# Splitting the way from a ternary network to differential-attention keys into two-tile halves, and sending the first block's query and key transfers from two queues

## The chip, the cores and the metric

The kernel runs on all 8 cores of one Trainium2 chip. Two cores share a batch element: both run its whole causal part, and each keeps half of its tokens from the differential attention on. The cores exchange nothing. The metric is the device time of the slowest core in microseconds (us); lower is better.

## The reference

Four stages follow one another on `x` of 4 x 1024 tokens with 128 channels, each with a residual and a layer norm over the channels:

```python
x = LN(x + causal_transformer(x))      # 4 layers, 16 heads of 8, ALiBi mask; each with LN, attention, LN, FFN 128-512-128
x = LN(x + ternary_ffn(x))             # silu(x w1) * (x w2), gelu(h1), gelu(h2), w3; each with a scale per column
x = LN(x + differential_attention(x))  # 16 heads, q/k/v of x, no mask; x1 - lambda * x2
x = LN(x + switch_ffn(x))              # 8 experts 128-512-128, every token takes its best expert
```

The kernel computes each softmax with the row maximum taken off first, and splits each float32 query and key into three bfloat16 parts (`part1`, `part2`, `part3`), so that the score matmuls run in bfloat16 with a contraction over the parts.

## The kernel before

**Tiles and stages.** The 1024 tokens are 8 tiles of 128. In the causal part they form three blocks: block 0 with 4 tiles, blocks 1 and 2 with 2 tiles each. A `Side` (index `k`) is the token-wise work of one block between two attentions: sides 0 to 2 only normalise and project `x` for layer 0, later ones do the output projection, the FFN, and the projection for the next layer. A `Unit` is the attention of one block for a team of 4 heads; units 0 to 47 are causal, units 48 to 55 differential (48 to 51 for the first two own tiles, 52 to 55 for the other two).

**A unit.** TensorE makes scores into PSUM banks (`score`, L1202, mask L1231), VectorE reduces each bank to its maxima (`maxima`, L1632 and L1638, up to 512 columns each). `found` (L1648), `split` on GpSimd (L1077, L1079), `turn_max` (L1272) and `max_out` (L1656) turn the negated maxima into extra rows of the query buffer, which SyncE moves with the DMA `max_rows` (L1010). TensorE then makes the scores again, turned, with the maximum taken off (`turned`, L1215), ScalarE takes exp (`exp`, L1541), and TensorE multiplies by the values (`values`, L1260).

**The first block.** `x` arrives in two DMAs, tiles 0 to 3 (L905) and tiles 4 to 7 (L909). Side 0 then runs `stats` (L1698), `moments` (L1705, L1707), `root` on GpSimd (L1129), four `norm` (L1714), a turn on TensorE (L1285), a copy on ScalarE (L1492), and the projections of q and k (L1344) and v (L1355). q and k are split by ScalarE (`part1` L1523, `part2` L1530) and VectorE (`rest` L1764, `part3` L1769; on GpSimd for other blocks). `load` (L876) then moves the parts into `q_buf` and `k_buf`: per part 3, 2 and 1 DMAs for q and as many for k, so 12 DMAs per side, all from SyncE's queue. Sides 1 and 2 share buffers, so ScalarE's `part1` of side 2 waits until the transfers of side 1 have landed.

**The ternary network.** It runs in two halves (`h`) of 4 tiles: `t_turn`, `gate` and `up` (L1371), `h1` and `h2` (L1381), `w3` (L1392, two banks of 2 tiles each), then `t_scale` (L1782), `t_add` (L1789), `t_stats` (L1794), `t_moments` (L1800, L1802), `t_root` (L1146), `t_norm` (L1807), `p_turn` (L1285), `t_copy` (L1553), the projections `pk` and `pq` (L1405) and `pv` (L1413). The keys are split by `pk1` (L1574), `pk_rest` (L1812), `pk2` (L1579) and `pk3` (L1817), and moved by 6 DMAs (`keys`). While half 1 runs, the first 32 score banks of units 48 to 51, which need only the keys of half 0, are made in between. The other 96 banks need the keys of half 1.

**What sets the order.** All engines run a list that a planner (`Plan`) makes in Python when the kernel is built: it simulates the engines with a cost, a rank, a list of predecessors and, for DMAs, a time to landing per task, and takes at each free moment the ready task of lowest rank. TensorE is in order: what the planner put first is waited for. Scores and turned scores are issued as "fills" of one or two banks; two banks on opposite halves of the array's rows run side by side.

```python
at = (3.7, 6.8, 6.8)[a.blk]                       # when x of a block is taken to have landed
add("SP", ("landed", k), 0.0, (), 0, at=at)
add("SP", ("load", k, part), 0.55 * (2 * (3 - part) + (part == 0 and l > 0)),
    [(f"part{part + 1}", k, x) for x in "qk"] + exps, 1, lands=3.0)
```

Of the kernel before, what the change touches and what calls it, by code (L numbers as in the profile page):

```python
# [7 lines left out]
ALU = mybir.AluOpType  # L8
# [4 lines left out]
P = 128  # L13
# [406 lines left out]
def make_plan(units, sides):  # L420
# [34 lines left out]
    for a in sides:  # L455
        k, c, nt, W = a.index, a.chain, a.nt, a.W
        behind = [("v", a.prev.index)] if a.prev and a.prev.project is not None else []
        if a.ffn is not None:
# [4 lines left out]
            item(("turn", k), 0.22 * nt, [("normalise", g) for g in sorted({u.stack for u in team})] + behind, ("copy", k, "turn"))  # L463
# [8 lines left out]
            item(("turn_norm", k), 0.22 * nt, norm(k, "first", nt, [("add", k, "proj")]), ("copy", k, "turn_norm"))  # L472
# [17 lines left out]
        if a.project is not None:  # L490
# [15 lines left out]
            moved = [("load", a.prev.index, part) for part in range(3)] if behind2 else []  # L506
# [11 lines left out]
            for part in range(3):  # L518
                add("SP", ("load", k, part), 0.55 * (2 * (3 - part) + (part == 0 and l > 0)), [(f"part{part + 1}", k, x) for x in "qk"] + exps, 1, lands=3.0)


    def search(u, banks):

        n = u.index
        for i in banks:
            b = u.banks[i]
            masked = bool(u.diagonals("score", i))
            needs = []
            if u.causal:
                needs = [("load", into[u.layer, blk].index, part) for blk in range(u.blk + 1) for part in range(3)]  # L530
# [4 lines left out]
            add("PE", ("score", n, i), 0.012 + cols / 2400 + 0.08 * masked, needs, 9, signals=("ring_full",), takes=True,  # L535
# [4 lines left out]
    def attend(u):  # L540
# [9 lines left out]
        for i, b in enumerate(u.st):  # L550
            at = u.st0 + i
            masked = bool(u.diagonals("turned", i))
            add("PE", ("turned", n, i), 0.012 + u.seen(i) / 2400 + 0.08 * masked, [("max_rows", n)], 9, signals=("st_full",),
# [22 lines left out]
        add("PE", ("turn_out", g), 0.22 * u.nt, [("evac", g)], 2, signals=("ring_full",), takes=True)  # L576
# [19 lines left out]
    for h in range(2):  # L596
        finals = [a.index for a in sides if a.final and (a.blk == 0) == (h == 0)]
        normed = [("norm", k, "third", t) for k in finals for t in range(sides[k].nt)]
        item(("t_turn", h), 1.25, normed, ("t_copy", h, "in"), 3)
# [20 lines left out]
        add("DVE", ("t_moments", h), 0.85, [("t_stats", h, t) for t in range(HT)], 1, signals=("t_moments",) * HT + ("t_var",))  # L620
        add("POOL", ("t_root", h), 1.0, [("t_moments", h)], 0, signals=("t_rstd",))
        for t in range(HT):
# [1431 lines left out]
```

## Time and profile before

| | us |
|---|---|
| median of 3 runs | 823.56 (822.14 to 823.96) |
| the profiled execution | 822.38 |
| its span on the slowest core (core 0), from first to last instruction | 820.6 |
| spans of the other seven cores | 811.4 to 819.9 |
| TensorE busy | 747.9 (91%) |
| VectorE busy | 601.8 (73%) |
| ScalarE busy | 550.9 (67%) |

A matmul's busy time is modelled and the matmuls overlap, so a TensorE at 91% is one that seldom stands idle, not one at its peak. Times in the rows are counted from the first instruction of the core. "SPq" rows are SyncE issuing DMAs. What stands in brackets is how long the engine had been idle before, and what it had waited for.

### The profile page before, as it was taken

The page shows a single profiled execution, that of the slowest core. Times are in us where ns is not written, and L with a number is a line of the kernel's source. Part 1 is how long each engine was busy: PE and PEld are TensorE (multiplying, and loading weights), DVE is VectorE, ACT ScalarE, POOL GpSimd, SP SyncE. Part 2 cuts the span into 40 slices and gives each one's busy share as a digit, 9 for nine tenths or more (in the row PEclk, how much of TensorE's full clock was granted, in tenths as well). Part 3 has the DMA queues.
Part 4 walks back from the last instruction along what each step waited for, and adds up shares of the span by engine and source line. Part 5 has one row for each costly group of instructions (what it writes and reads, how often), then busy time and mean ns, then how long its engine had stood idle before and what let it go on. Part 6 is the DMA issues. An engine that isn't in the chain of part 4 may idle for free.

```text
span 820.6 us, 22322 instructions; the slowest of 8 cores (811.4 to 820.6 us)
## 1 busy us (share of the span) xinstructions
PE 747.9 (91%) x7832; PEld 424.0 (52%) x7832; DVE 601.8 (73%) x1472; ACT 550.9 (67%) x1059; POOL 177.9 (22%) x284
## 2 busy tenths in 40 slices
PE   4599999999989999999899999988999779998996
PEld 2354465655545555645555555543553324444996
DVE  3789889898888998878999988932162799970433
ACT  2257858879877878986877878792242117899552
POOL 1213123224313321503331531230010000201000
PEclk9769999999999999999999999998999958999999
DMA  5454312010100210100210010020112120000000
GB/s 108 123 151 151 95 28 79 3 44 4 44 2 21 66 46 3 28 18 10 79 45 2 20 53 2 9 79 6 33 41 88 52 58 3 2 2 2 1 8 7
DMA packets 38487, 33.16 MB, mean 40 GB/s; under 512 B 6896, under 2 KB 33520, under 8 KB 38128
## 3 DMA queue, kind: packets, MB, share of 16 engines
q1 hardware_dynamic: 38384, 31.74, 14.0%
q8 instruction: 70, 1.15, 0.6%
q14 instruction: 33, 0.27, 0.1%
HBM read 16.23 MB, written 0.26 MB: 20 GB/s over the span
## 4 chain that ended last, share of the span: by engine, by line
PE 67%; DVE 13%; issue 8%; ACT 7%; DMA 2%; SPq 2%; POOL 0%; POOLq 0%; ACTq 0%; DVEq 0%
PE psum L1260 17%; PE psum L1202 10%; DVE parts L1638 8%; PE psum L1215 8%; PE psum L1381 7%; ACT probs L1541 4%; PE psum L1314 4%; PE psum L1322 4%; PE psum L1231 3%; PE psum L1344 2%; PE psum L1448 2%; PE psum L1457 2%; SPq L876 2%; DVE diff_parts L1638 2%; PE psum L1285 2%
## 5 line engine op out<-in xcount | busy, mean ns | idle before, releaser
L1541 ACT ACTIVATE probs<-psum 128x512 f32<-128x512 f32 (+1 forms) x736 | 376.2, 588 | 93.2 <-PE psum L1231 48.6
L1638 DVE TENSOR_REDUCE parts<-psum 128x4 f32<-128x512 f32 (+2 forms) x640 | 362.4, 613 | 38.7 <-PE psum L1202 19.5
L1202 PE MATMUL psum<-k_buf,q_buf 64*128 64x512 bf16 (+3 forms) x896 | 196.9, 349 | 17.0 <-DVE parts L1638 3.8
L1260 PE MATMUL psum<-probs,v_aug 128*18 128x256 f32 (+3 forms) x2816 | 191.0, 385 | 8.6 <-ACT probs L1541 6.9
L1215 PE MATMUL psum<-q_buf,k_buf 64*128 64x256 bf16 (+3 forms) x1408 | 188.4, 275 | 3.2 <-DMA q_buf<-maxT 1.6
L1202 PEld LDWEIGHTS psum<-k_buf,q_buf 64*128 64x128 bf16 x896 | 61.9, 95 | 114.0 <-ACT probs L1541 35.7
L1231 PE MATMUL psum<-eye,later 64*128 64x128 bf16 (+1 forms) x1280 | 113.8, 209 | 0.0
L1260 PEld LDWEIGHTS psum<-probs,v_aug 128*18 128x18 f32 x2816 | 64.9, 97 | 73.6 <-ACT probs L1541 23.2
L1215 PEld LDWEIGHTS psum<-q_buf,k_buf 64*128 64x128 bf16 x1408 | 72.1, 94 | 53.5 <-ACT probs L1541 21.5
L1231 PEld LDWEIGHTS psum<-eye,later 64*128 64x128 bf16 x1280 | 85.2, 97 | 20.7 <-issue 2.6
L1077 POOL CAST max_bf<-neg_max 128x8 bf16<-128x8 f32 (+1 forms) x56 | 11.1, 198 | 243.5 <-DVE neg_max L1648 243.5
L1089 POOL TENSOR_TENSOR o_rec<-o_sum,minus_one 128x16 f32<-128x16 f32 (+1 forms) x14 | 50.8, 3632 | 40.0 <-DVE o_sum L1665 40.0
L1632 DVE TENSOR_REDUCE parts<-psum 128x4 f32<-128x512 f32 (+1 forms) x96 | 54.2, 594 | 7.0 <-PE psum L1231 6.8
L1638 DVE TENSOR_REDUCE diff_parts<-psum 128x4 f32<-128x512 f32 x64 | 40.2, 680 | 21.3 <-PE psum L1202 21.3
L1608 ACT ACTIVATE k_buf<-psum,eb 128x256 f32<-128x256 f32 x64 | 26.6, 473 | 23.9 <-PE psum L1448 22.3
L1322 PE MATMUL psum<-f,hid 128*128 128x128 f32 x256 | 37.7, 292 | 2.6 <-ACT hid L1498 1.2
L1314 PE MATMUL psum<-xnT,f 128*128 128x256 f32 (+1 forms) x96 | 37.3, 489 | 0.2 <-ACT xnT L1492 0.2
L1322 PEld LDWEIGHTS psum<-f,hid 128*128 128x128 f32 x256 | 32.6, 198 | 7.6 <-DVE parts L1638 4.0
L1679 DVE TENSOR_TENSOR x<-xb,psum 128x256 f32<-128x256 f32 (+1 forms) x24 | 12.1, 505 | 28.6 <-PE psum L1322 20.4
L1381 PE MATMUL psum<-probs,th 128*128 128x512 f32 x64 | 31.2, 642 | 0.0
L1129 POOL TENSOR_TENSOR rstd<-var_eps,neg_half 128x2 f32<-128x2 f32 (+1 forms) x30 | 24.3, 809 | 28.3 <-DVE var_eps L1707 24.7
L1492 ACT ACTIVATE hid<-psum,lcols 128x256 f32<-128x256 f32 (+1 forms) x48 | 25.6, 553 | 6.3 <-PE psum L1314 5.8
(156 smaller groups left out, 794.3 us busy)
## 6 DMA issues: line engine op xcount, KB each, us to landing
k_buf<-k_part SPq DMA_DIRECT2D x36, 128.0 KB, 2.4
q_buf<-q_part SPq DMA_DIRECT2D x60, 64.0 KB, 2.0
q_buf<-q_part SPq DMA_DIRECT2D x24, 128.0 KB, 2.4
k_buf<-k_part SPq DMA_DIRECT2D x48, 64.0 KB, 2.0
f<-in_layer_f SPq DMA_DIRECT2D x8, 256.0 KB, 3.4
th<-in_tern_h SPq DMA_DIRECT2D x2, 1024.0 KB, 7.2
f<-in_moe_w SPq DMA_DIRECT2D x8, 256.0 KB, 3.3
th<-in_moe_w SPq DMA_DIRECT2D x8, 256.0 KB, 3.4
```

Source lines behind the costliest of these rows:

```text
L1089: nc.gpsimd.tensor_tensor(o_rec[:, p, 0:nt], sums[:, :, :, HD], minus_one[:, 0:nt, :], ALU.pow).then_inc(A["o_step"], 1)
L1202: mm = nc.tensor.matmul(b[:, col:col + m], queries_of(u)[rows, pair, r * P:(r + 1) * P], k_buf[rows, u.layer % 2, pair, kb * HALF:kb * HAL ...
L1215: mm = nc.tensor.matmul(b[:, col:col + w], k_buf[rows, u.layer % 2, pair, j * P:(j + 1) * P], queries_of(u)[rows, pair, c0:u.W], start=beg ...
L1231: return nc.tensor.matmul(dst, later[rows, turned, part, :], ones, start=False, stop=ends)
L1260: mm = nc.tensor.matmul(bank(PV_BANK)[32 * h:32 * h + SUMS, c0:u.W], v_augs[u.layer % 2][:, j, u.team // 2 * TEAM + h, (HD + 1) * u.part:( ...
L1314: nc.tensor.matmul(dst[:, 0:a.W], f1[:, a.ffn, f * P:(f + 1) * P], turned_of(a), start=True, stop=True)\
L1322: mm = nc.tensor.matmul(dst[:, token_cols(t)], hids[a.chain][:, f, token_cols(t)], f2[:, a.ffn, f, :], start=f == 0, stop=f == FT - 1)
L1381: mm = nc.tensor.matmul(dst, w[:, i, f * P:(f + 1) * P], src[:, i, tern_cols(h)], start=i == 0, stop=i == FT - 1)
L1541: nc.scalar.activation(probs[:, at % PROBS, 0:u.seen(i)], b, ACT.Exp).then_inc(A["exp_done"], 1)
L1608: nc.scalar.activation(experts_hidden(b, n)[:, f, :], src, ACT.Gelu_apprx_tanh, bias=eb1[:, n, f:f + 1])\
L1632: taken = nc.vector.tensor_reduce(parts[:, r, h:h + 3:2, c:c + m // P], b[:, 0:2 * m].rearrange("p (h c k) -> p h c k", h=2, k=P), op=ALU. ...
L1638: taken = nc.vector.tensor_reduce(parts[:, r, h, c:c + m // P], b[:, col:col + m].rearrange("p (c k) -> p c k", k=P), op=ALU.max, axis=AX.X)
```

## The change

1. **Costs and times in the planner.** A turn of `nt` tiles is costed at 0.03 + 0.11 nt instead of 0.22 nt; the mask by its number of diagonal pieces (0.054 each) instead of 0.08; DMAs of `load` at 0.63 each with 2.4 to landing; `x` of blocks 1 and 2 is taken to land at 10.9 instead of 6.8, that of block 0 at 3.9 instead of 3.7.
2. **`load` per operand.** q and k are moved by tasks of their own, each waiting for its own part. For side 0 the three tasks for k are issued by ScalarE's queue instead of SyncE's, behind ScalarE's `part2` of k.
3. **Two tiles at a time behind the ternary network.** `t_moments`, `t_root`, `p_turn`, the copy (`p_copy`), `pk`, `pk1`, `pk_rest`, `pk2` and `pk3` run per two tiles. The DMAs of the keys stay as they are and wait for both.
4. **Late queries.** In half 1 the VectorE steps of the queries (`pq_out`), of the values (`pv_out`) and of the own tokens (`own`) come behind both `pk3`.
5. **exp's table.** A small exp of which nothing reads the result stands behind `pk2` of half 1, so that the table is loaded there.

```diff
-                at = (3.7, 6.8, 6.8)[a.blk]
+                at = (3.9, 10.9, 10.9)[a.blk]
...
-            item(("turn2", k), 0.22 * nt, norm(k, "second", nt, here) + weights + (behind if a.ffn is None else []), ("copy", k, "turn2"))
+            item(("turn2", k), 0.03 + 0.11 * nt, norm(k, "second", nt, here) + weights + (behind if a.ffn is None else []), ("copy", k, "turn2"))
...
-                add("SP", ("load", k, part), 0.55 * (2 * (3 - part) + (part == 0 and l > 0)), [(f"part{part + 1}", k, x) for x in "qk"] + exps, 1, lands=3.0)
+                for x in "qk":
+                    add("ACT" if (k, x) == (0, "k") else "SP", ("load", k, x, part), 0.63 * (3 - part + (part == 0 and l > 0 and x == "q")),
+                        [(f"part{part + 1}", k, x)] + exps + ([("part2", k, x)] if (k, x) == (0, "k") else []), 1, lands=2.4)
...
-        add("DVE", ("t_moments", h), 0.85, [("t_stats", h, t) for t in range(HT)], 1, signals=("t_moments",) * HT + ("t_var",))
...
+        for i in range(2):
+            mine = range(2 * i, 2 * i + 2)
+            add("DVE", ("t_moments", h, i), 0.4, [("t_stats", h, t) for t in mine], 1, signals=("t_moments",) * 2 + ("t_var",))
+            add("POOL", ("t_root", h, i), 0.7, [("t_moments", h, i)], 0, signals=("t_rstd",))
...
+            item(("pk", h, i), 0.44, [("p_copy", h, i)], ("pk_rest", h, i), 1)
...
+            add("DVE", ("pk3", h, i), dve_cost(2 * P), [("pk2", h, i)], 1, signals=("pk3",))
...
-        add("DVE", ("pq_out", h), 3 * dve_cost(HALF // 2) + 0.15, [("pq", h)], 1, signals=("q_step",) * 3, frees=("pq", h))
+            add("SP", ("keys", h, part), 0.72 * (3 - part), [(after, h, i) for i in range(2)] + end, 1, lands=2.4)
+        add("DVE", ("pq_out", h), 3 * dve_cost(HALF // 2) + 0.15, [("pq", h)] + last_keys, 1, signals=("q_step",) * 3, frees=("pq", h))
...
+    add("ACT", ("exp_table",), 0.2, [("pk2", 1, i) for i in range(2)], 0, table="exp")
...
+        def move_in(e, k, x_, part):
...
+            e.wait_ge(C[name], value(name, task))
+            if x_ == "q":
+                move_part(e, part, q_parts[a.chain][:, part, 0:a.W], q_bufs[a.blk], Q_PARTS, A[f"q_loaded{a.blk}"])
+            else:
+                move_part(e, part, k_parts[a.chain][:, part, 0:a.W], k_buf[:, l % 2, :, a.cols], K_PARTS, A[f"k_loaded{a.blk}"])
...
+                def exp_table():
+
+                    nc.scalar.activation(lam_exp[:, 0, :], neg_half[:, 0:HEADS // 2], ACT.Exp)
```

The planner gives nearly every engine another order from this. Three places follow.

VectorE at the start of the kernel, before: statistics (`stats`), moments and norms of side 0, with one statistics instruction of side 1 ahead of the four norms.

```order
L1698 BN_STATS stats<-x 128x6 x4
L1705 BN_AGGR mv<-stats 128x2 x4
L1707 TENSOR_SCALAR var_eps<-mv 128x4
L1698 BN_STATS stats<-x 128x6
L1714 TENSOR_SCALAR xhat<-x,mv,rstd 128x128 x4
L1698 BN_STATS stats<-x 128x6
```

VectorE there, after:

```order
L1727 BN_STATS stats<-x 128x6 x4
L1734 BN_AGGR mv<-stats 128x2 x4
L1736 TENSOR_SCALAR var_eps<-mv 128x4
L1743 TENSOR_SCALAR xhat<-x,mv,rstd 128x128 x4
L1727 BN_STATS stats<-x 128x6 x2
L1769 TENSOR_SCALAR q_0<-psum,lcols 128x512
```

The statistics of side 1 moved behind the norms of side 0.

ScalarE in the first block, before (`k_0` is the float32 key of side 0, `k_1` that of side 1):

```order
L1523 ACTIVATE k_part<-k_0 128x512
L1530 ACTIVATE q_part<-q_0 128x512
L1492 ACTIVATE xnT<-psum,lcols 128x256
L1530 ACTIVATE k_part<-k_0 128x512
L1506 ACTIVATE k_1<-psum,lcols 128x256
L1523 ACTIVATE k_part<-k_1 128x256
L1523 ACTIVATE q_part<-q_1 128x256
```

ScalarE there, after:

```order
L1546 ACTIVATE k_part<-k_0 128x512
L883 DMA k_buf<-k_part 16x8x512 x3
L1508 ACTIVATE xnT<-psum,lcols 128x256
L883 DMA k_buf<-k_part 16x8x512 x2
L1522 ACTIVATE k_1<-psum,lcols 128x256
L1539 ACTIVATE q_part<-q_1 128x256
L1539 ACTIVATE k_part<-k_1 128x256
L883 DMA k_buf<-k_part 16x8x512
L1546 ACTIVATE q_part<-q_1 128x256
```

Six DMA issues now stand among ScalarE's steps of sides 0 and 1.

VectorE from the norms of ternary half 1 on, before (`diff_parts` rows are maxima of units 48 to 51):

```order
L1807 TENSOR_SCALAR x<-x,mv,rstd 128x128 x4
L1638 TENSOR_REDUCE diff_parts<-psum 128x4 x3
L1848 TENSOR_SCALAR x_own<-x,own 128x256
L1850 SCALAR_TENSOR_TENSOR x_own<-x,own,x_own 128x256
L1638 TENSOR_REDUCE diff_parts<-psum 128x4 x3
L1812 SCALAR_TENSOR_TENSOR k_0<-psum,tcols,k_part 128x512
L1823 TENSOR_SCALAR q_0<-psum,own 128x256
L1825 SCALAR_TENSOR_TENSOR q_0<-psum,own,q_0 128x256
```

VectorE there, after, from the last two norms on:

```order
L1836 TENSOR_SCALAR x<-x,mv,rstd 128x128 x2
L1667 TENSOR_REDUCE diff_parts<-psum 128x4
L1842 SCALAR_TENSOR_TENSOR k_0<-psum,tcols,k_part 128x256
L1667 TENSOR_REDUCE diff_parts<-psum 128x4
L1848 TENSOR_TENSOR k_part<-k_0,k_part 128x256
L1667 TENSOR_REDUCE diff_parts<-psum 128x4
L1842 SCALAR_TENSOR_TENSOR k_0<-psum,tcols,k_part 128x256
L1667 TENSOR_REDUCE diff_parts<-psum 128x4
L1848 TENSOR_TENSOR k_part<-k_0,k_part 128x256
L1667 TENSOR_REDUCE diff_parts<-psum 128x4
L1854 TENSOR_SCALAR q_0<-psum,own 128x256
```

The key steps are halved and alternate with maxima; the own tokens and the queries moved behind them.

## Rows read from the trace of the kernel before

**Rows 1.** Spans and granted TensorE clock of the cores.
```profile
core 0: 820.6 us, clock 0.963
...
core 7: 811.4 us, clock 0.970
```

**Rows 2.** Busy us by stretch, core 0: PE, PEld, DVE, ACT, POOL, clock, DMA, GB/s.
```profile
30.00:100.00 70.00, 62.44 (x716) 33.70 (x715) 62.40 (x149) 41.84 (x84) 16.68 (x27) 0.85 0.43 128
100.00:560.00 460.00, 437.74 (x5476) 246.45 (x5475) 388.63 (x938) 372.29 (x713) 133.06 (x193) 1.00 0.11 31
...
650.00:730.00 80.00, 68.21 (x616) 27.79 (x620) 76.41 (x154) 47.00 (x91) 8.64 (x21) 0.85 0.06 16
730.00:760.00 30.00, 26.47 (x331) 13.23 (x322) 4.70 (x23) 29.27 (x60) 4.42 (x4) 1.00 0.01 2
760.00:821.00 61.00, 53.62 (x372) 50.09 (x371) 23.19 (x82) 26.71 (x61) 2.09 (x3) 0.98 0.02 5
```

**Rows 3.** Timeline of core 0, first block: start, us, engine, line, operation.
```profile
5.67 1.01 POOL L1129 TENSOR_TENSOR rstd<-var_eps,neg_half 128x4 f32<-128x4 f32 x1 [2.73 <-DVE var_eps L1707]
...
10.99 0.29 DVE L1698 BATCH_NORM_STATS2 stats<-x 128x6 f32<-128x128 f32 x1 [5.47 <-DMA x<-in_x]
11.20 1.10 DVE L1714 TENSOR_SCALAR xhat<-x,mv,rstd 128x128 f32<-128x128 f32 x4
...
12.44 1.09 PE L1285 MATMUL psum<-ident,xhat 128*128 128x128 f32 x4 [7.37 <-DVE xhat L1714]
...
21.34 0.63 ACT L1530 ACTIVATE k_part<-k 128x512 bf16<-128x512 f32 x1 [0.55 <-DVE k L1764]
...
27.50 1.89 SPq L876 DMA_DIRECT2D q_buf<-q_part  x3
...
30.09 0.61 PE L1202 MATMUL psum<-k_buf,q_buf 64*128 64x512 bf16 x2
...
34.66 0.60 SPq L876 DMA_DIRECT2D k_buf<-k_part  x1
...
38.51 0.42 ACT L1523 ACTIVATE q_part<-q 128x256 bf16<-128x256 f32 x1 [8.63 <-DMA k_buf<-k_part]
...
44.90 0.61 PE L1215 MATMUL psum<-q_buf,k_buf 64*128 64x512 bf16 x2 [1.58 <-DMA q_buf<-maxT]
```

**Rows 4.** Time to landing of the identity's DMA, core 0, issued at 2.60.
```profile
DMA to landing us min/median/max: 5.0/5.0/5.0
```

**Rows 5.** Timeline of core 7, first block.
```profile
7.86 1.10 DVE L1714 TENSOR_SCALAR xhat<-x,mv,rstd 128x128 f32<-128x128 f32 x4
...
30.84 0.58 SPq L876 DMA_DIRECT2D k_buf<-k_part  x1
...
32.89 0.42 ACT L1523 ACTIVATE q_part<-q 128x256 bf16<-128x256 f32 x1 [6.38 <-DMA k_buf<-k_part]
...
39.17 0.61 PE L1215 MATMUL psum<-q_buf,k_buf 64*128 64x512 bf16 x2 [1.32 <-DVE parts L1638]
```

**Rows 6.** TensorE's waits in 100 to 560, core 0: us in total, times, longest.
```profile
PE psum L1260 <- ACT probs L1541: 3.7, 9, 0.8
```

**Rows 7.** Timeline of core 0 behind the ternary network.
```profile
648.85 0.42 DVE L1782 TENSOR_TENSOR xb<-psum,trows 128x256 f32<-128x256 f32 x1
...
659.56 0.75 DVE L1812 SCALAR_TENSOR_TENSOR k<-psum,tcols,k_part 128x512 f32<-128x512 f32 x1 [0.67 <-ACT k_part L1574]
...
661.31 0.48 DVE L1823 TENSOR_SCALAR q<-psum,own 128x256 f32<-128x256 f32 x1 [0.99 <-PE psum L1405]
...
664.55 7.40 DVE L1638 TENSOR_REDUCE diff_parts<-psum 128x4 f32<-128x512 f32 x12
...
676.01 1.28 ACT L1541 ACT_TABLE_LOAD   x1 [11.92 <-PE psum L1215]
...
682.41 0.69 DVE L1638 TENSOR_REDUCE diff_parts<-psum 128x4 f32<-128x512 f32 x1 [1.00 <-PE psum L1202]
...
728.30 0.69 DVE L1638 TENSOR_REDUCE parts<-psum 128x4 f32<-128x512 f32 x1 [0.51 <-PE psum L1202]
```

More of the change, by code:

```diff
@@ L505, in make_plan @@
             done = [("part3", a.prev.index, "q"), ("part3", a.prev.index, "k")] if behind2 else []
-            moved = [("load", a.prev.index, part) for part in range(3)] if behind2 else []
+            moved = [("load", a.prev.index, x, part) for x in "qk" for part in range(3)] if behind2 else []
             add("DVE", ("q_out", k), dve_cost(W) + 0.1, [("q", k)] + done, 1, signals=("added",), frees=("q", k))
@@ L526, in search @@
             b = u.banks[i]
-            masked = bool(u.diagonals("score", i))
+            marks = len(u.diagonals("score", i))
             needs = []
             if u.causal:
-                needs = [("load", into[u.layer, blk].index, part) for blk in range(u.blk + 1) for part in range(3)]
+                needs = [("load", into[u.layer, blk].index, x, part) for blk in range(u.blk + 1) for x in "qk" for part in range(3)]
             else:
@@ L625, in make_plan @@
-        add("ACT", ("t_copy", h, "out"), act_cost(HALF), [("p_turn", h), ("up", h, FT - 1)], 0, signals=("emptied",),
-            frees=("p_turn", h))
-        was = [("pk3", 0)] if h else []
-        moved = [("keys", 0, part) for part in range(3)] if h else []
-        item(("pk", h), 0.87, [("t_copy", h, "out")], ("pk_rest", h), 1)
-        item(("pq", h), 0.87, [("t_copy", h, "out")], ("pq_out", h), 1)
-        item(("pv", h), 1.2, [("t_copy", h, "out")], ("pv_out", h), 1)
-        add("ACT", ("pk1", h), act_cost(HALF) + 0.09, [("pk", h)] + was + moved, 0, signals=("pk1",))
@@ L636, in make_plan @@
+        copied = [("p_copy", h, i) for i in range(2)]
+        last_keys = [("pk3", h, i) for i in range(2)] if h else []
+        item(("pq", h), 0.87, copied, ("pq_out", h), 1)
+        item(("pv", h), 1.2, copied, ("pv_out", h), 1)
         for part, after in enumerate(("pk1", "pk2", "pk3")):
-            add("SP", ("keys", h, part), 0.55 * (3 - part), [(after, h)] + end, 1, lands=3.0)
-        add("DVE", ("pq_out", h), 3 * dve_cost(HALF // 2) + 0.15, [("pq", h)], 1, signals=("q_step",) * 3, frees=("pq", h))
+            add("SP", ("keys", h, part), 0.72 * (3 - part), [(after, h, i) for i in range(2)] + end, 1, lands=2.4)
@@ L1565, in tern_gelu, with pk1 @@
                     return run
-                def pk1(h):
+                def pk1(h, i):
+                    mine = slice(2 * P * i, 2 * P * (i + 1))
                     if h:
-                        e.wait_ge(R["pk3"], value("pk3", ("pk3", 0)))
+                        e.wait_ge(R["pk3"], max(value("pk3", ("pk3", 0, n)) for n in range(2)))
                         e.wait_ge(R["keys0"], MOVED)
```

162 lines of the change are left out of this document (85 added, 77 removed).

## The prediction

> **What bounds the kernel now.** I read the spans of the cores first [rows 1], then the busy time by stretch [rows 2], then the timeline where an engine stands idle. The slowest core takes 820.6 us and the fastest 811.4, with the same program and the same clock within 0.007. So something that differs by core costs up to 9.2, and the trace should show where. By stretch, TensorE is busy 437.7 of 460 us from 100 to 560: there the kernel is as long as TensorE's work, and its 22.3 us of idle time are all that another order can win. From 650 to 730 VectorE is busy 76.4 of 80, from 730 to 760 ScalarE 29.3 of 30, and then TensorE again [rows 2]. An edit is worth what it does to the engine that is full in its stretch, or to the time before the engines are full.
>
> The first block is such a time [rows 3]. GpSimd has the root of side 0 at 6.68 (5.67 + 1.01), but the norms start at 11.20: a statistics instruction of side 1 stands ahead of them, and it waits until 10.99 for the second half of `x`. In core 7 the same norms start at 7.86 [rows 5], since its half landed earlier. The first turned scores, from which on all three large engines have work, start at 44.90 in core 0 and at 39.17 in core 7 [rows 3, 5]. So 5.7 of the 9.2 us between the two cores are there at 45 us already.
>
> **The change part by part.**
>
> *Side 1's statistics behind side 0's norms.* This comes from the landing time 10.9 in the planner. The norms can start at 6.7 and end at 7.8, just behind the identity's landing at 2.60 + 5.0 = 7.6 [rows 4]. TensorE's turn then starts at 12.44 - 4.46 = 7.98 in core 0. Until 10.99 VectorE again waits for `x`, but now for nothing that side 0 needs: q of side 0 reaches it at about 12.3. All of side 0's steps move by 4.46, less where they meet VectorE's queue.
>
> *ScalarE issues the k transfers.* `part2` of k ended at 21.97 (21.34 + 0.63) and will end at 17.5. Behind it stand 3, 2 and 1 issues among ScalarE's steps of sides 0 and 1. No ScalarE issue is in this trace; twelve SyncE issues of side 1 take from 27.50 to 35.26, 0.65 each [rows 3]. I take 0.65 here too; the bounds are 0.4 (SyncE's row is the nearest, and a part of it may be the queue) and twice 0.65. What is queued behind them on ScalarE: the copy of side 1, its `k_out`, both `part1` and `part2`, and the whole of side 1 waits for those. With 0.65, the k tasks end at 23.2, having pushed side 1's `part1` of q to 22.2. Without any issue on ScalarE it would stand near 21.2 (side 1's norms stand behind VectorE's k steps, which is the cover). SyncE has nothing to do from 18.1 (end of q's six issues) to 22.2, so it could have taken the k transfers itself with an end at about 22. By rows the second queue therefore gains nothing: it costs about 1.0, which the 22.2 contains, and 3.2 more if an issue takes 1.3; at 0.4 it costs nothing. The trace has 0.65 per issue back to back on one queue; whether two queues at once go faster no row shows, but here they overlap for 0.6 us only.
>
> The Trainium skill, "DMA: Bandwidth & Descriptors", section "Issuing engines are not separate DMA queues", says that transfers from all issuing engines run on the same 16 DMA engines and interleave, so that a second issuer saves only issue time. It speaks against the second queue: of the 6 x 0.65 = 3.9 us of issues taken off SyncE only that issue time could be won, so by it the term is between 0 and -3.9, and the rows put it at the end without a gain.
>
> *From there to the first turned scores.* Side 1's twelve transfers start at 22.2 instead of 27.50 and take the same 7.76: the last is issued by 29.9. In core 0 side 2's `part1` started 3.25 behind the end of the last issue (38.51 against 35.26), in core 7 1.47 (32.89 against 31.42) [rows 3, 5]. From that `part1` to the first turned scores it takes 6.39 in core 0 and 6.28 in core 7. So they start between 29.9 + 1.47 + 6.28 = 37.7 and 29.9 + 3.25 + 6.39 = 39.5. For core 0 I take 39.1, a gain of **5.8**. The first scores gain less, 3 to 4: TensorE still does side 2's projections ahead of them in its order. At what rate does a gain there reach the end? Between core 0 and core 7, 5.7 there went with 9.2 at the end. A rate below one is possible where VectorE, which has its maxima to do in any case, becomes the later engine: then only the 3 of the first scores. I take one for one: 5.8, with 3.0 and 9.2 as the ends.
>
> *The order of the causal part.* Instructions and their costs stay; only the order moves, as the planner's turns become cheaper and its masks dearer or cheaper by their pieces. Counted in TensorE's two orders up to `h1`, the fills go from 702 (514 of two banks) to 714 (502 of two banks). If each of the 12 new fills costs what one bank takes alone, about 0.28 (512 columns at the full clock and the mask), that is +3.4. Neighbouring lone fills on opposite halves can still run side by side; counted by the fuller half of every run of fills, the two orders differ by only 0.4. In the other direction, at most a part of the 22.3 us of idle time is there; a better fitted order could win 3 of it, a seventh. I take **0**, from -3 to +3.4.
>
> *Two tiles at a time, late queries.* Behind `w3` VectorE is the bound [rows 7]: from 648.85 until its last maxima at 728.30 it idles 0.67 (for `pk1`), 0.99 (for `pq`), 1.00 at 682.41 and 0.51 at the end, 3.2 in all. That the keys land earlier is worth nothing beyond these, as maxima that need no new keys cover the rest: in core 0 they run out at the very moment at which the keys are there. I count only VectorE: the first two waits go (1.66), because maxima now stand between the key steps; two more of the 32 early maxima are done ahead of `w3` (20 against 18 at the second `w3`), which is 1.2 at 7.40 / 12 = 0.62 each. The halves cost more: `pk_rest` of 512 columns takes 0.75, an instruction of 256 takes 0.42, so 0.1 each for `pk_rest` and `pk3`, and 0.3 for a second set of moments: 0.5. Own tokens and queries are postponed, not saved. Together 1.66 + 1.2 - 0.5 = **2.4**. TensorE works at half its clock for much of this stretch (0.85 on average over 650 to 730 [rows 2]); since VectorE is the bound, I count nothing for that. For half 0 (600 to 618) TensorE is full and the same split gives 0.
>
> *exp's table.* The load takes 1.28 at 676.01, on the way from the first turned scores to the first exps [rows 7]. It moves to where ScalarE idles (it idles 11.92 before it). Whether it shows at the end: VectorE is the bound until 729, so at first only its 1.00 of waiting at 682.41, for TensorE that had waited for these exps, can go; from 730 to 760 ScalarE is full and runs what is left over [rows 2]. I take **0.6**, from 0 to 1.28.
>
> The Trainium skill, "ScalarE: Activation LUTs", section "What ACT_TABLE_LOAD costs", puts a load at about 2.7 with its drain. The row has 1.28, which decides; by the Trainium skill's figure the term would be at most 2.7.
>
> **The sum.** 5.8 + 0 + 2.4 + 0.6 = 8.8. The profiled execution took 822.38 (span 820.6 and 1.8 around it), so 813.6; it lies 1.2 below the median of 823.56, from which the same gain gives 814.8. I predict the middle of the two, **814.2**.
>
> **The rivals.**
>
> *The front is converted badly, or the new order takes back.* The scores of the first units come only 3 earlier and VectorE sets the pace from there, or ScalarE's issues take 1.3, or the 12 lone fills cost 3.4. Each takes 2.8 to 3.4 from the sum: 814.2 + 3.2 = 817.4, with two of them 820. For it: VectorE is busy 62.4 of 70 from 30 to 100, as much as TensorE [rows 2]. Against: core 7 shows the opposite.
>
> *Core 7's rate.* The front is worth 9.2, as between the cores [rows 1], or the order wins 3: 814.2 - 3.4 = 810.8. For it: the slowest core sets the time, and the change takes out just what differs by core, so the cores should come together.
>
> *Slower.* TensorE is in order, and turns are now costed at 0.47 for four tiles; where it is put ahead of a copy or a norm that isn't ready, everything behind it stops. One wait of this kind costs 0.41 (3.7 in 9) [rows 6]. From 26 further such waits in the causal part's 460 us on, 10.7 us, the kernel is slower: 825. The trace has few waits of the kind, so this needs a doubling of them against a sum of several sure terms.
>
> *The change does not do what it says.* Norms of block 0 still wait, for the identity or the weights, if these land later once nothing else does: then 4.46 shrinks. In this trace the identity is there at 7.6, and only later landings could do it; it is one way into the first rival.
>
> **How the numbers follow.** Forecast, the middle within 2.5: 0.62. First rival: 0.20, at 817.4 and up to 820. Core 7's rate: 0.10, at 810.8. Slower than before: 0.04. The rest, 0.04, is a gain eaten up entirely. A measurement of this kernel can tell about 0.2%, 1.6 us, from no change. So faster 0.92, within 0.04, slower 0.04. The range: 809.5, which takes in core 7's rate, to 819.5, which takes in most of the first rival.
>
> **What would show it.** Right: block 0's norms at 6.7 to 8 in every core; the first turned scores between 37.5 and 39.5 in every core; the spread of the cores' spans under 5 instead of 9.2; a k issue on ScalarE of 0.6 to 0.7; TensorE busy about 95% from 100 to 560, as now; VectorE without a wait at the key steps and its last maxima about 80 - 2.4 behind `w3`'s second bank; a table load in ScalarE's idle time before the differential exps. Wrong: first turned scores at 39 but an end that moved by less than 5, or TensorE idle for more than 26 us of those 460 (the order), or maxima that run out before the keys have landed (then the keys' landing was the bound, and the two-tile steps are worth more or less than I say).

## The result and the profile after

| | before | after |
|---|---|---|
| median, first comparison (4 runs each) | 823.03 us (822.14 to 823.96) | 818.77 us (817.73 to 819.79) |
| ratio, 95% interval | | 0.9948 [0.9927, 0.9969] |
| ratio of a second comparison | | 0.9959 [0.9942, 0.9977] |
| span of the slowest core, profiled execution | 820.6 (core 0) | 816.0 (core 2) |
| spans of all cores | 811.4 to 820.6 | 812.6 to 816.0 |

The kernel is faster by 3.4 to 4.3 us. I had forecast 8.8. In some executions the cores of a die ran longer at a lower granted clock; the medians below hold these executions, the ratios leave them out. Where the rest is can be read by placing milestones in both traces. The first two columns are the slowest cores, the last two core 7, whose first block was the earliest in the kernel before: the second half of `x` landed 4.6 us behind its issue there, and 6.9 in the changed kernel, whose norms don't wait for it.

| start or end, us | before, core 0 | after, core 2 | before, core 7 | after, core 7 |
|---|---|---|---|---|
| first turned scores | 44.90 | 39.81 | 39.17 | 38.91 |
| gates of half 0 | 552.08 | 545.78 | 545.34 | 544.45 |
| first `w3` | 599.07 | 591.46 | 589.32 | 590.12 |
| `w3` of half 1, second bank's end | 648.81 | 645.51 | 639.05 | 642.46 |
| last differential exp's end | 754.73 | 750.12 | 745.50 | 746.71 |
| span | 820.6 | 816.0 | 811.4 | 812.6 |

From one line to the next, core 0 against core 2: 5.1 won at the first turned scores, 1.2 more by the gates and 1.3 by the first `w3`; then 4.3 lost until the second `w3` of half 1, and 1.3 won until the last exp. The 1.2 and the 1.3 are no more than the clock: between 60 and 600 us TensorE's granted clock is at half for 10.2 us in core 0 of before and for 3.4 in core 2 after, which by half the difference is 3.4 us of time. In core 7, which has no gain at the front, the same stretch between the `w3`s costs 2.6, and this core has become slower.

The cores and the stretches of the changed kernel, core 2; they answer to [rows 1, 2]:

```profile
core 0: 814.1 us, clock 0.964
...
core 2: 816.0 us, clock 0.965
...
core 7: 812.6 us, clock 0.966
```

```profile
30.00:100.00 70.00, 64.38 (x749) 33.53 (x751) 62.93 (x151) 46.26 (x91) 16.73 (x27) 0.90 0.48 125
100.00:560.00 460.00, 435.87 (x5425) 245.24 (x5418) 386.06 (x938) 369.43 (x708) 133.33 (x194) 1.00 0.12 30
560.00:650.00 90.00, 84.32 (x287) 42.25 (x285) 36.29 (x101) 23.27 (x38) 7.08 (x10) 0.97 0.16 49
650.00:730.00 80.00, 73.36 (x678) 29.83 (x676) 73.77 (x148) 53.42 (x105) 8.26 (x21) 0.85 0.06 17
```

From 100 to 560 nothing seems changed: TensorE idles 24.1 instead of 22.3.

The first block in core 0, which answers to [rows 3]:

```profile
6.95 1.11 DVE L1743 TENSOR_SCALAR xhat<-x,mv,rstd 128x128 f32<-128x128 f32 x4 [1.20 <-POOL rstd L1143]
...
8.20 1.09 PE L1299 MATMUL psum<-ident,xhat 128*128 128x128 f32 x4 [3.13 <-DVE xhat L1743]
...
17.12 2.04 ACTq L883 DMA_DIRECT2D k_buf<-k_part  x3
...
31.24 0.60 SPq L883 DMA_DIRECT2D k_buf<-k_part  x1
...
33.32 0.42 ACT L1539 ACTIVATE q_part<-q 128x256 bf16<-128x256 f32 x1 [5.63 <-DMA k_buf<-k_part]
...
40.57 0.61 PE L1229 MATMUL psum<-q_buf,k_buf 64*128 64x512 bf16 x2 [1.53 <-DMA q_buf<-maxT]
```

The norms no longer wait for side 1. The turn follows their end at 8.06 (6.95 + 1.11); the identity had landed at 7.1, 4.5 behind its issue. An issue on ScalarE takes 2.04 / 3 = 0.68. Side 1's last transfer is issued at 31.84, where I had 29.9.

The stretch that lost, TensorE: before in core 0 (these rows stand in no group), then after in core 2 and in core 0:

```profile
609.17 1.02 PE L1371 MATMUL psum<-xnT,tw 128*128 128x512 f32 x2
610.11 1.96 PE L1405 MATMUL psum<-xnT,dwi 128*128 128x512 f32 x4
611.90 1.05 PE L1413 MATMUL psum<-dwi,xnT 128*128 128x128 f32 x8
612.79 10.46 PE L1381 MATMUL psum<-probs,th 128*128 128x512 f32 x24
```

```profile
603.28 1.05 PE L1429 MATMUL psum<-dwi,xnT 128*128 128x128 f32 x8
604.17 1.02 PE L1385 MATMUL psum<-xnT,tw 128*128 128x512 f32 x2
607.20 8.80 PE L1395 MATMUL psum<-probs,th 128*128 128x512 f32 x16 [2.01 <-DVE probs L1804]
```

```profile
607.43 7.11 PE L1395 MATMUL psum<-probs,th 128*128 128x512 f32 x16 [2.01 <-DVE probs L1804]
```

Before, the last `up` (L1371) stands ahead of the queries and values of half 0 (L1405, L1413), and `h1` of half 1 follows without a gap. After, it stands behind them, and `h1` waits 2.01 for VectorE's product of it. VectorE's rows in core 2 say why the product is late:

```profile
603.28 0.48 DVE L1842 SCALAR_TENSOR_TENSOR k<-psum,tcols,k_part 128x256 f32<-128x256 f32 x1 [0.81 <-ACT k_part L1595]
...
605.32 0.75 DVE L1777 TENSOR_TENSOR v_aug<-psum,trows 128x256 f32<-128x256 f32 x2
605.98 0.41 DVE L1863 TENSOR_TENSOR q<-q,q_part 128x256 f32<-128x256 f32 x1
606.31 0.74 DVE L1804 SCALAR_TENSOR_TENSOR probs<-psum,tcols,k_buf 128x512 f32<-128x512 f32 x1
```

The key, query and value steps of half 0 stand ahead of it on VectorE. All eight cores wait 2.00 or 2.01 there. In core 2 the following 16 matmuls then take 8.80 and in core 0 7.11: the granted clock falls behind the wait in the one and not in the other.

```profile
605.00:610.00 5.00, 2.99 (x6) 1.35 (x6) 2.38 (x7) 2.12 (x3) 0.00 (x0) 0.84 0.64 174
610.00:615.00 5.00, 5.00 (x11) 2.02 (x10) 0.00 (x0) 0.69 (x1) 0.00 (x0) 0.82 0.16 41
```

This is core 2; in core 0 both stretches have 1.00. Of the 4.3 lost, 2.0 is the wait and 1.7 the clock (8.80 - 7.11); the rest is a pair of early scores more.

### The profile page after: what moved, and what is told of

Its sections match the earlier page's. It is cut to its first block, busy times and chain, and to the rows that moved or that the text cites. A ratio compares the mean times of both kernels' runs of the same rounds, so it can differ in the third digit from the quotient of the medians.

```text
span 816.0 us, 22331 instructions; the slowest of 8 cores (812.6 to 816.0 us)
## 1 busy us (share of the span) xinstructions
PE 750.3 (92%) x7836; PEld 424.1 (52%) x7836; DVE 598.8 (73%) x1478; ACT 552.1 (68%) x1066; POOL 178.5 (22%) x286
## 4 chain that ended last, share of the span: by engine, by line
PE 74%; ACT 8%; issue 8%; DVE 8%; DMA 1%; SPq 0%; POOL 0%; POOLq 0%; ACTq 0%; DVEq 0%
PE psum L1274 19%; PE psum L1216 11%; PE psum L1229 10%; PE psum L1395 7%; ACT probs L1557 6%; PE psum L1336 4%; PE psum L1328 4%; PE psum L1245 4%; DVE parts L1667 3%; PE psum L1358 2%; PE psum L1299 2%; PE psum L1464 2%; PE psum L1473 2%; PE psum L1385 2%; DVE diff_parts L1667 1%
## 5 line engine op out<-in xcount | busy, mean ns | idle before, releaser
L1216 PE MATMUL psum<-k_buf,q_buf 64*128 64x512 bf16 (+3 forms) x896 | 194.5, 345 | 16.1 <-ACT probs L1557 4.4
L1229 PE MATMUL psum<-q_buf,k_buf 64*128 64x256 bf16 (+3 forms) x1408 | 186.1, 275 | 3.6 <-DMA q_buf<-maxT 1.2
L1245 PE MATMUL psum<-eye,later 64*128 64x64 bf16 (+1 forms) x1280 | 114.4, 208 | 0.0
L1091 POOL CAST max_bf<-neg_max 128x8 bf16<-128x8 f32 (+1 forms) x56 | 10.9, 195 | 253.8 <-DVE neg_max L1677 253.8
L1634 ACT ACTIVATE k_buf<-psum,eb 128x256 f32<-128x256 f32 x64 | 26.6, 472 | 23.9 <-PE psum L1464 22.3
L1395 PE MATMUL psum<-k_buf,th 128*128 128x512 f32 x64 | 29.0, 598 | 0.3 <-ACT k_buf L1583 0.3
```

Source lines behind the costliest of these rows:

```text
L1216: mm = nc.tensor.matmul(b[:, col:col + m], queries_of(u)[rows, pair, r * P:(r + 1) * P], k_buf[rows, u.layer % 2, pair, kb * HALF:kb * HAL ...
L1229: mm = nc.tensor.matmul(b[:, col:col + w], k_buf[rows, u.layer % 2, pair, j * P:(j + 1) * P], queries_of(u)[rows, pair, c0:u.W], start=beg ...
L1245: return nc.tensor.matmul(dst, later[rows, turned, part, :], ones, start=False, stop=ends)
L1395: mm = nc.tensor.matmul(dst, w[:, i, f * P:(f + 1) * P], src[:, i, tern_cols(h)], start=i == 0, stop=i == FT - 1)
L1634: nc.scalar.activation(experts_hidden(b, n)[:, f, :], src, ACT.Gelu_apprx_tanh, bias=eb1[:, n, f:f + 1])\
```

## The experiments

Each kernel's median stands beside its ratio to the kernel before, which ran beside it on the same chip; 0.001 is 0.82 us. "Theory now" in an expectation is what I thought when that kernel ran, with the runs ahead of it known.

**The first block alone (e1).** The kernel before, with three lists in the changed kernel's order:

```diff
 plan.order["DVE"] of the first block
-('stats', 1, 'second', 0)
 ('norm', 0, 'second', 0)
...
 ('norm', 0, 'second', 3)
+('stats', 1, 'second', 0)
 ('stats', 1, 'second', 1)
-('moments', 1, 'second')
-('norm', 1, 'second', 0)
-('norm', 1, 'second', 1)
 ('q_out', 0)
```

> The kernel before with one thing changed: the lists of VectorE, ScalarE and GpSimd in the first block (29, 19 and 12 tasks) stand in the order of the changed kernel; everything behind them and all of SyncE's and TensorE's order stay as before, and the k transfers stay on SyncE. My theory (a gain at the first turned scores reaches the end one for one): norms at 7.0 in every core, first turned scores at 39.5 to 40.6, and the time 4 to 5 us under the kernel before, 818 to 819. Rival A (half of such a gain is lost on the way, as VectorE sets the pace of the first units): 2 to 2.5 under, 820.5 to 821. Rival B (order and landing together matter): nothing, within 1 of before.

Measured: 818.24, ratio 0.9961 [0.9948, 0.9974], so 3.2, between the theory and rival A. The front came, a little earlier than expected: first turned scores at 37.9 to 39.4 in all cores. But the spans still differ by 7.7 (810.1 to 817.8), with nearly the same start. Cores 0 and 1 have their first turned scores at 39.19 and 39.27 and their gates at 550.58 and 545.36. Here is the same place in both, core 0 first:

```profile
100.40 2.07 PE L1344 MATMUL psum<-f,hid 128*128 128x128 f32 x8 [0.20 <-DVE parts L1660]
102.26 0.63 PE L1302 MATMUL psum<-ident,o_sb 128*128 128x128 f32 x2
102.69 1.61 PE L1344 MATMUL psum<-f,hid 128*128 128x128 f32 x8
```

```profile
100.03 1.16 PE L1344 MATMUL psum<-f,hid 128*128 128x128 f32 x8 [0.20 <-DVE parts L1660]
101.03 0.38 PE L1302 MATMUL psum<-ident,o_sb 128*128 128x128 f32 x2
101.25 1.06 PE L1344 MATMUL psum<-f,hid 128*128 128x128 f32 x8
```

```profile
101.00:102.00 1.00, 1.00 (x6) 1.00 (x6) 1.00 (x2) 0.99 (x4) 0.00 (x0) 0.50 0.00 0
```

The last row is core 0: it has half the clock (1.2 of 2.4 GHz), core 1 the full one, with the same instructions and the same four short waits (0.42, 0.15, 0.15, 0.20) in the 3 us ahead. By stretches of 5 us, such a fall lasts 3.4 us. Cores 0, 2, 3, 4 and 7 have two between 60 and 545 us (near 100 and near 240, in core 3 both near 240), cores 1, 5 and 6 none, and exactly those three are the fast ones, 810.1 to 811.8. The kernel before has none to two per core, at the same two places; the changed kernel has none in any core. That is a gain of the new order which my count of fills could not see.

**The second queue (e2, e6).** K transfers back on SyncE, once in the changed kernel and once on top of e3:

```diff
+        plan.order["ACT"] = [t for t in plan.order["ACT"] if t[0] != "load"]
+        at = plan.order["SP"].index(("load", 0, "q", 0))
+        plan.order["SP"] = plan.order["SP"][:at] + [("load", 0, x, part) for part in range(3) for x in "qk"] + plan.order["SP"][at + 3:]
```

> The changed kernel with the six k transfers of the first block issued by SyncE, in between those of q; no other engine's order changes. My prediction's term: the second queue gains nothing and costs about 1.0, so this kernel is 0 to 1.0 faster than the changed one (817.8 to 818.8), with side 1's part1 on ScalarE about 1 earlier and first turned scores at 38.8 to 39.8. Rival (the second queue takes 3.9 us of issues off SyncE and this is what brought first turned scores from 44.9 to about 40): 2 to 4 slower, with first turned scores at 42 or later.

> The changed kernel with the last up of half 1 ahead of pq and pv of half 0 (which gave 814.5), and besides that the first block's k transfers on SyncE. Theory (the second queue is worth nothing, since what the q and k transfers take on one queue hides beside side 1's and 2's steps): within 0.7 of 814.5. My prediction's term: up to 1.0 faster, 813.5. Rival (the second queue brings something): over 1 slower, 815.5 or more.

Measured: e2 816.72, 0.9947 [0.9926, 0.9967]; e6 814.64, 0.9918 [0.9891, 0.9946]. The first is the changed kernel's ratio (0.9948 and 0.9959), the second that of e3 below. First turned scores at 38.0 to 39.5 in e2. The rival, 2 to 4 slower with first turned scores at 42 or later, falls. A gain or a cost of the second queue can't be told from nothing here, and the 1.0 that I had forecast lies within these intervals. What the Trainium skill says in "DMA: Bandwidth & Descriptors", section "Issuing engines are not separate DMA queues", that a second issuer saves only issue time, agrees with these runs.

**The last `up` ahead (e3).** One predecessor more for two tasks of half 0:

```diff
-        item(("pq", h), 0.87, copied, ("pq_out", h), 1)
-        item(("pv", h), 1.2, copied, ("pv_out", h), 1)
+        item(("pq", h), 0.87, copied + [("up", 1, FT - 1)] * (h == 0), ("pq_out", h), 1)
+        item(("pv", h), 1.2, copied + [("up", 1, FT - 1)] * (h == 0), ("pv_out", h), 1)
```

> The changed kernel in which the projections pq and pv of half 0 of the ternary network stand behind the last up of half 1 on TensorE, so that VectorE's last product for half 1 comes ahead of its query and value steps of half 0. Two of the 20 early maxima fall behind the second w3 (18 again, as before). Theory now: in the changed kernel TensorE waits 2.0 for that product at the start of h1 of half 1 and then runs 16 matmuls at half clock for a while, 3.0 to 4.0 in all; without it the wait is under 0.5 and the time falls by 3.3 less 1.2 for the two maxima, to 816 to 817. Rival (VectorE sets the end from here on in any case): the wait goes and the time stays within 0.7 of the changed kernel, 818 to 819.

Measured: 814.47, 0.9918 [0.9898, 0.9937]; more than expected. By the ratios it is 2.5 to 3.4 faster than the changed kernel. The place in core 0:

```profile
603.10 1.05 PE L1429 MATMUL psum<-dwi,xnT 128*128 128x128 f32 x8
603.99 10.46 PE L1395 MATMUL psum<-probs,th 128*128 128x512 f32 x24
```

No wait, and the 24 matmuls take 10.46 as before. This version beats both kernels. The rival, that VectorE sets the end in any case, falls: what is lost ahead of the second `w3` is lost at the end.

**No table ahead (e4).** 

```diff
         plan.run()
+        plan.order["ACT"].remove(("exp_table",))
```

> The changed kernel without the small exp that loads the table ahead; all orders stay, the load falls before the first differential exp. My prediction's term: 0.6 slower (0 to 1.28), 819.4. Rival A: VectorE is the bound until its last maxima and the turned scores wait for banks anyway, so nothing, within 0.3. Rival B: the full 1.28, since ScalarE is full behind 725.

Measured: 817.90, 0.9963 [0.9950, 0.9976], against 817.70 and 0.9959 of the changed kernel (e5). The difference, 0.3, and up to 1.3 against the other ratios of kernels with the load ahead (0.9947 and 0.9948), is less than the intervals leave open, so the times don't decide between the theory and the rivals. The traces say more. Core 0 of the changed kernel, then core 0 of e4; the cores are within 0.1 of each other ahead of these rows:

```profile
666.24 3.65 DVE L1667 TENSOR_REDUCE diff_parts<-psum 128x4 f32<-128x512 f32 x6
684.30 8.13 DVE L1667 TENSOR_REDUCE parts<-psum 128x4 f32<-128x512 f32 x13
```

```profile
666.20 3.66 DVE L1668 TENSOR_REDUCE diff_parts<-psum 128x4 f32<-128x512 f32 x6
668.90 1.28 ACT L1558 ACT_TABLE_LOAD   x1 [11.73 <-PE psum L1230]
672.18 0.21 DVE L1686 COPY maxT<-psum 16x128 bf16<-16x128 bf16 x1 [1.00 <-PE psum L1287]
686.14 8.13 DVE L1668 TENSOR_REDUCE parts<-psum 128x4 f32<-128x512 f32 x13
```

With the load in the way VectorE waits 1.00 for TensorE, then longer at two more places, and is 1.8 later. From the second `w3` of half 1 to the last differential exp it takes 105.97 in the mean of e4's eight cores, 104.62 in the changed kernel's and 104.71 in e5's. So in this stretch the load ahead is worth about 1.3, not nothing, and rival A doesn't fit.

**The changed kernel again, and each half undone (e5, e7, e8).** e7 and e8 give one half back its single piece of four tiles. e7 also has the last `up` ahead, as e3, and doesn't hold back half 1's queries, values and own tokens. The line is e7's; the changed kernel has two pieces of two tiles in both halves:

```diff
+PIECES = (((0, 2), (2, 4)), ((0, 4),))
```

> The changed kernel itself, once more, beside the next three: 817 to 819.

> The changed kernel with the last up of half 1 ahead of pq and pv of half 0, and half 1 of the way to the keys as in the kernel before: four tiles in one piece, queries, values and own tokens not held back; exp's table still ahead. My prediction's term for this part: 2.4, so 816.9 against 814.5. What the two traces say (from the second w3's end to the last differential exp it takes 105.9 in core 0 before and 105.4 to 106.0 with the up first): nothing to 0.5, 814.5 to 815.0, because VectorE's waits that go come back at other places.

> The changed kernel with only half 0 of the way to the keys undone: four tiles in one piece there, half 1 stays by two tiles. Theory (the loss of 3 to 4 us sits in half 0, whose key steps of two tiles push the last gate and up and VectorE's product behind them): the wait of 2.0 at h1 of half 1 is gone and the time is 814 to 815.5. Rival (the wait comes from something else, the cheaper turns in the planner for one): the wait stays and the time is 817 to 819.

Measured: e5 817.70, 0.9959 [0.9942, 0.9977]. e7 817.99, 0.9959 [0.9943, 0.9976]: 3.4 slower than e6 beside it. So two tiles and late queries in half 1 come out above the 2.4 that I had forecast, and my reading of the two traces, nothing to 0.5, was wrong. In the mean of the eight cores e7 takes 2.6 longer than e6 from the second `w3` to the last exp: 1.0 of it up to the last maxima, and 1.6 behind them (26.2 against 24.6), where the planner's order changes too. e8 815.44, 0.9927 [0.9900, 0.9955]: with half 0 whole the wait is gone and 2.6 are won, with no other part of the change undone. The loss sits in half 0's two-tile steps.

**The parts on the kernel before (e9, e10, e11).** e9 is the kernel before with parts 3 to 5, e10 the same with half 0 whole, e11 part 1 alone:

```diff
-                at = (3.7, 6.8, 6.8)[a.blk]
+                at = (3.9, 10.9, 10.9)[a.blk]
...
-            item(("turn2", k), 0.22 * nt, norm(k, "second", nt, here) + weights + (behind if a.ffn is None else []), ("copy", k, "turn2"))
+            item(("turn2", k), 0.03 + 0.11 * nt, norm(k, "second", nt, here) + weights + (behind if a.ffn is None else []), ("copy", k, "turn2"))
```

> The kernel before with parts 3 to 5 of the change alone (two tiles at a time behind the ternary network in both halves, late queries, exp's table), at the old costs, old landing times and with the old load tasks: all orders up to the second half's gates are those of before, waits in the first block included. Theory now: the wait at h1 of half 1 is there (2.0, with the half clock behind it 2.6 to 4.3) and the stretch from the second w3 to the last differential exp is 1.7 to 3.3 shorter, so the kernel is 0 to 2 slower than before. My prediction's terms: 3.0 faster.

> The same, with half 0 left in one piece of four tiles. Theory now: no wait at h1 of half 1, and the gain of half 1 alone, 1.7 to 3.3 faster than before. My prediction's terms: 3.0 faster, the same as for the run above, since it counts half 0 at nothing. Rival (the gain of half 1 that another run showed, 3.3, was the planner's order there and not the two tiles): within 1 of before.

> The kernel before with part 1 of the change alone: costs of turns, masks and loads and the landing times in the planner; the k transfers stay on SyncE and everything behind the ternary network is as before. The same front as in the run with the three lists moved (3.2 to 3.5 faster), and besides the new order of the causal part. Theory now: the new order has no stretch of half clock between 60 and 545 us in any core, where the old one has up to two of 3.4 us, and every core starts the gates of half 0 by 546.5, so the time is 5 to 6.5 under before. My prediction's terms: 5.8 for the front and 0 for the order, 5.8 in all. Rival (the order gives nothing): 3.2 to 3.5.

Measured: e9 822.48, 1.0021 [1.0007, 1.0035], 1.7 slower; e10 819.86, 0.9977 [0.9963, 0.9991], 1.9 faster; between them half 0, 3.6. The wait is in e9's trace (its own line numbers) and not in e10's:

```profile
PE psum L1407 <- DVE probs L1816: 2.0, 1, 2.0
```

e11: 826.68, 1.0066 [1.0048, 1.0083], 5.4 slower, where every theory had a gain. Its front is right (norms at 6.6 to 7.0, first turned scores at 39.6 to 40.9), but the gates of half 0 start at 553.8 to 557.7, against 544.5 to 546.5 in the changed kernel, with the same costs; what differs is the load tasks. Each core has two or three falls of the clock between 60 and 545 us. In the planner's order e11 has 735 fills up to `h1`, 21 more than the changed kernel; at my 0.28 each that is 5.9, and two or three falls at 1.7 are 3.4 to 5.1, together 9 to 11, which is what the gates are late. It fits, but no run took the two apart, and the 0.28 is doubtful. From the first turned scores to the gates the changed kernel takes 505.4 to 506.4, and e1's cores without a fall 506.1 to 506.8, in an order with 12 fills less: those 12 show no cost. With its falls taken out at 1.7 each e11 takes 509.9 to 511.6. So some 4 to 5 us are the order apart from the clock, and what in the order costs them stays open. The changed kernel's core 0 and e11's core 2, 60 to 540:

```profile
60.00:540.00 480.00, 458.19 (x5782) 257.84 (x5782) 418.48 (x1015) 389.03 (x750) 143.38 (x206) 1.00 0.15 39
```

```profile
60.00:540.00 480.00, 457.43 (x5677) 257.19 (x5675) 414.76 (x997) 381.20 (x733) 138.17 (x199) 0.99 0.13 36
```

TensorE is busy to within 0.8 us the same time, and does 105 matmuls less in it. The busy time sees neither lost overlap nor a lower clock.

**The old first block in the new order (e12).** The lists of e1 the other way round, on top of e6.

```diff
 plan.order["DVE"] of the first block
+('stats', 1, 'second', 0)
 ('norm', 0, 'second', 0)
...
 ('norm', 0, 'second', 3)
-('stats', 1, 'second', 0)
```

> The kernel of the fastest runs so far (the changed kernel, last up ahead of pq and pv, k transfers on SyncE: 814.6, ratio to before 0.9918) with only the first block put back: the 29, 18 and 12 tasks of VectorE, ScalarE and GpSimd stand in the order of the kernel before, so that the norms wait for the second half of x again. All behind it stays. Theory (the front reaches the end one for one wherever the order behind it has no stretch at half clock; the 3.2 that the front brought in the old order were 5.5 less such stretches): first turned scores at 39 to 45 by core, no half clock between 60 and 545 us, 4.5 to 5.5 slower than that kernel, 819 to 820. Rival (only some 0.6 of a gain at the front reaches the end): 3.2 slower, 817.8.

Measured: 815.76, 0.9919 [0.9903, 0.9935], against 814.64 and 0.9918 of e6: 0.1 to 1.1, the number of neither theory. The norms start at 7.3 to 10.4 in its cores and the first turned scores at 37.6 to 41.2, not 39 to 45. No core has a fall of the clock between 60 and 545 us, with the old lists in the new order. In the mean of the eight cores the first turned scores and the gates are both 1.1 later than e6's (39.60 against 38.52, 544.93 against 543.84): what is lost at the front does reach the gates one for one, only it is 1.1 and not some 5. The lists are those of before, but q's and k's transfers are tasks of their own. Compare its core 2 with e10's core 0, which has the old lists and the old load tasks; both rows are ScalarE's `part1` of q of side 2:

```profile
34.20 0.42 ACT L1564 ACTIVATE q_part<-q 128x256 bf16<-128x256 f32 x1 [5.04 <-DMA k_buf<-k_part]
```

```profile
37.09 0.42 ACT L1566 ACTIVATE q_part<-q 128x256 bf16<-128x256 f32 x1 [8.41 <-DMA k_buf<-k_part]
```

The norms start at 10.36 and 10.03. The first transfer starts at 17.31, right behind q's `part1`, in the one, and at 18.56, behind k's, in the other; in the end side 2 is 2.9 earlier, and the first turned scores stand at 41.20 against 43.48. These are two cores; in the mean of all eight, norms that start 2.1 later than e6's move e12's first turned scores by 1.1, and norms that start 2.4 later than e1's move e10's by 2.3. So with the split load tasks a late `x` costs about half as much. That the tasks do it, and not the rest of the new order, is argued from the rows and has no run of its own.

## Why the prediction was wrong

The time, 818.77, lies in the range, but the gain is less than half of the 8.8.

**The step that failed** is in the part on two tiles at a time: "For half 0 (600 to 618) TensorE is full and the same split gives 0." It costs 3.4 (0.9959 against 0.9918, e5 and e6), 3.6 (e9 against e10) or 2.6 (e5 against e8). The early turns and keys of half 0 have a lower rank than the gates of half 1, so they move in between these, the last `up` falls behind queries and values, and its product on VectorE behind their steps. TensorE is in order and was full, which is exactly why every wait there reaches the end. I had named this mechanism as the rival "slower", but looked for it in the causal part. The orders of the two kernels show the last `up` on the other side of `pq` and `pv`, which could be seen ahead of any run.

**The front, 5.8, and the order, 0.** They don't add up as I had them. Alone the front gives 3.2 (e1). The 5.8 was read from the latest core of a late profile: in the mean of the eight cores the first turned scores stand at 42.56 in the profile of before, at 41.31 in e10's with the same lists, and at 39.01 in e1's. And the 9.2 between cores 0 and 7, my upper rate, was not the front's alone: core 0 of before has those 10.2 us at half clock between 60 and 600 us and core 7 none.

Everything but half 0's wait is 6.7 (e3); less the 1.9 of half 1 (e10) this leaves 4.8 for front, order and load tasks together, a remainder and not a run of its own. In the new order the front's lists give 0.1 to 1.1 (e12). Three more things are behind it. The first turned scores moved by 5.1 (slowest core), not 5.8: side 1's last issue came at 31.84 instead of 29.9, and from side 2's `part1` on it took 7.25 instead of 6.4. The split of the load tasks, to which I gave no price, does part of the same work.

And an order isn't worth 0 within 3 whatever it is: it goes from 5.4 slower with the front's gain in it (e11) to one without a fall of the clock between 60 and 545 us. In the changed kernel the order wins mostly those falls: with 1.7 taken out for each, the way from the first turned scores to the gates is 505.5 to 507.2 in the cores of before, and 505.4 to 506.4 in the changed kernel, which has none there. Apart from the clock my 0 held. My bounds, -3 to +3.4, were too narrow for what another order can do. The rival "the order takes back" held a chance of 0.20 as the case in which the front counts 3; it happened in e1 and e11, not in the changed kernel.

**Two tiles and late queries in half 1, 2.4, and the table, 0.6.** On the kernel before both together give 1.9 (e10), and the split between them was wrong. Most of the waits [rows 7] changed place rather than went; VectorE, core 2:

```profile
651.17 0.48 DVE L1842 SCALAR_TENSOR_TENSOR k<-psum,tcols,k_part 128x256 f32<-128x256 f32 x1 [0.28 <-ACT k_part L1595]
...
653.49 0.48 DVE L1842 SCALAR_TENSOR_TENSOR k<-psum,tcols,k_part 128x256 f32<-128x256 f32 x1 [0.30 <-ACT k_part L1595]
...
676.43 1.89 DVE L1667 TENSOR_REDUCE diff_parts<-psum 128x4 f32<-128x512 f32 x3 [0.99 <-PE psum L1216]
...
723.52 0.41 DVE L1895 TENSOR_TENSOR x_own<-xb,psum 128x256 f32<-128x256 f32 x1
...
724.45 0.47 DVE L1904 BATCH_NORM_STATS2 stats<-x_own 128x6 f32<-128x128 f32 x2
724.84 0.67 DVE L1667 TENSOR_REDUCE parts<-psum 128x4 f32<-128x512 f32 x1
```

From the second `w3` to the last maxima it takes 80.0 (645.51 to 725.51) instead of 80.2; in core 0 79.6. I had 77.8, so the gain that I had worked out as VectorE's saved waits did not come there. Without the table ahead the stretch is even 81.4 in the mean (e4), against 80.0 in the changed kernel; in e10 it is 82.1, and the gain lies behind the last maxima, where the last exp follows after 22.3 instead of 25.7. VectorE now has 0.9 of the next step's work ahead of its last maxima, and to the last exp 1.3 are won. In the pair e7 and e6, too, 1.6 of 2.6 come from behind the last maxima. Right were the two more early maxima, though half 0's wait goes with them: e3 has 18 again. The table was loaded in ScalarE's idle time, as forecast, and its term was too small rather than too large: about 1.3 by the traces of e4, where I had 0.6. I had counted only VectorE's 1.00, and without the load ahead it waits longer at two more places. The load in core 2 of the changed kernel:

```profile
654.44 1.28 ACT L1617 ACT_TABLE_LOAD   x1
```

The Trainium skill ("ScalarE: Activation LUTs", section "What ACT_TABLE_LOAD costs") puts the load at about 1.28 and has about 2.7 with its drain. The row agrees on the load, and the 1.3 to 1.8 that VectorE is later in e4 stay under the sum with the drain.

**Right:** norms at 6.7 to 7.5 in every core; the slowest core's gain at the first turned scores within 0.7; the spread of the cores 3.4; an issue of 0.68 on ScalarE, and no gain to be seen from the second queue (whether it costs 1.0 the runs can't tell). Only four of eight cores had their first turned scores by 39.5; the latest had 40.57. TensorE's idle time from 100 to 560, 24.1, stayed under the 26 that I had set as the sign of a bad order. That sign says little: e11 stays under it too, with 23.4 to 24.3. The other sign did come: first turned scores near 39 and an end that moved by less than 5.

## What to carry to other kernels

Where an engine is full and works in order, a step that becomes ready earlier is not free: ask what it now overtakes, on the full engine and on the one that this engine waits for next. A new order from a planner is a change of its own and can be worth more than the edit that brought it, in either direction (5.4 slower to some 4.8 faster here, with front and load tasks in it); pin the lists and change one. Compare milestones by core, in the slowest and in an undisturbed one: busy shares hide both lost overlap and a lower clock.

## What the runs showed of the hardware

The granted clock falls to half for 3.4 us in some cores and not in others, at the same instruction and with the same short waits ahead, 0.4 us apart (e1, cores 0 and 1). There, 18 matmuls took 3.8 us (100.40 to 104.23) instead of 2.3. What decides it stays open. The 2.0 us wait at `h1` brought such a fall in core 2 of the changed kernel and not in its other seven; in e5, the same kernel, in cores 3 and 5.

When `x` lands differs by core and by execution, and with it what a wait for it costs: the norms of block 0 that wait for the second half start between 7.3 and 11.2 in four kernels' traces. The profile of before was a late one in most cores.
